# A windowed attention on one core: the maximum's subtraction on another engine, and two steps in another order

## The diff under test

The subtraction of the row maximum moves from VectorE to GpSimd in both halves: there it stands first in the iteration (half 0), and between the two key rotations (half 1). VectorE's `less_max` becomes `limit`, which waits for the earlier subtraction before it overwrites the maxima, and VectorE's second key product `k_cos(p, 1)` moves ahead of `normalise(p, 0)`. On ScalarE the copy of the turned values of half 0 moves ahead of the exponent. On TensorE the projection of the next tile's keys moves from behind the first part of `v_proj(p, 1)` to right behind the transposes of half 0, the last bank of which now stands behind the waits for the tile's inputs.

```diff
 # ScalarE
+                keep_values(p, 0)
                 exp(p, 0)
-                keep_values(p, 0)
                 swap_k(p, 0)
 # GpSimd
+            def less_max(p, h):
+                pool.wait_ge(s["mx"], 2 * p + h + 1)
+                taps = S[:, h, :, :, 0:SPAN].rearrange("p g i k -> p (g i) k")
+                rows = smax[:].rearrange("p (n o) -> p n o", o=1).broadcast_to([P, STRIPS * PER_HALF, SPAN])
+                pool.tensor_tensor(taps, taps, rows, ALU.subtract).then_inc(s["sub"], 1)
...
                     norm.root(pool, p + 1)
+                less_max(p, 0)
                 divide(p, 0)
                 rotate_k(p, 0)
+                less_max(p, 1)
                 rotate_k(p, 1)
 # VectorE
-            def less_max(p, h):
+            def limit(p, h):
...
                 dve.wait_ge(s["limited"], n + 1)
+                after(dve, s["sub"], n)
                 dve.tensor_reduce(smax[:], taps, AX_X, ALU.max).then_inc(s["mx"], 1)
-                dve.wait_ge(s["mx"], n + 1)
-                dve.tensor_tensor(taps, taps, rows(smax), ALU.subtract).then_inc(s["sub"], 1)
...
+                k_cos(p, 1)
                 normalise(p, 0)
-                k_cos(p, 1)
 # TensorE
-                turn(p, 0)
-                pe.wait_ge(s["kcos"], 2 * p + 2)
-                pe.wait_ge(s["ksw"], 4 * p + 4)
+                turn(p, 0, range(BANKS - 1))
                 if before:
                     pe.wait_ge(s["o_ev"], p)
                 if more:
                     pe.wait_ge(s["ctx_in"], 16 * p + 32)
                     pe.wait_ge(s["q_ev"], p + 2)
-                v_proj(p, 1, range(0, 1))
+                turn(p, 0, range(BANKS - 1, BANKS))
                 if more:
                     project_k(p + 1)
-                v_proj(p, 1, range(1, 2))
+                pe.wait_ge(s["kcos"], 2 * p + 2)
+                pe.wait_ge(s["ksw"], 4 * p + 4)
+                v_proj(p, 1, range(0, 2))
```

More of the change, by code:

```diff
@@ L485, in k_cos @@
                                   ALU.mult).then_inc(s["kcos"], 1)
-            def rows(stat):
-                return stat[:].rearrange("p (n o) -> p n o", o=1).broadcast_to([P, STRIPS * PER_HALF, SPAN])
             def taps_of(h):
                 return S[:, h, :, :, 0:SPAN].rearrange("p g i k -> p (g i) k")
-            def less_max(p, h):
+            def limit(p, h):
                 n = 2 * p + h
@@ L541, in body @@
                     gather(p - 1, 0)
-                less_max(p, 0)
+                limit(p, 0)
                 if not before:
@@ L547, in body @@
                     wv_low(dve, range(KT // 2, KT), s["wv_lo_b"])
+                k_cos(p, 1)
                 normalise(p, 0)
-                k_cos(p, 1)
                 if before:
                     gather(p - 1, 1)
-                less_max(p, 1)
+                limit(p, 1)
                 if more:
@@ L620, in score, with turn @@
                 last.then_inc(s["score"], 1)
-            def turn(p, h):
+            def turn(p, h, banks=range(BANKS)):
                 if isinstance(p, int) and p == 0:
@@ L626, in turn @@
                 pe.wait_ge(s["norm"], 2 * p + h + 1)
-                for b in range(BANKS):
+                for b in banks:
                     for g in range(STRIPS):
```

## The program it belongs to

```
q, k, v = pointwise(Wq, x), pointwise(Wk, cond), pointwise(Wv, cond)   # 64 x 64 weights, over channels
k, v = pad(k), pad(v);  idx = arange(T)[:, None] + arange(16)[None, :]
dots = einsum('bhdt,bhdtw->bhtw', qh, k[:, :, idx]) * scale
attn = softmax(dots, axis=-1)                 # over the 16 taps of the window
out  = einsum('bhtw,bhdtw->bhdt', attn, v[:, :, idx])
x = x + tanh(g) * pointwise(Wo, out)
```

## The kernel as it stood

| what | value |
|---|---|
| time, median of three runs | 838.24 us |
| the profiled execution: its own time / its span | 840.08 / 838.3 us |
| busy over the span: TensorE / VectorE / ScalarE / GpSimd | 91% / 69% / 44% / 38% |
| mean granted TensorE clock | 0.981 |
| one tile of the loop: from the attention's (L652) start at 126.83 us to that at 154.87 us | 28.04 us |
| GpSimd: one rotation, its product (L436) and its sum (L440, the shorter ones) | 1.29 and 1.28 us |
| GpSimd: low part of the key weight (L431), root (L139) | 1.28, 0.55 us |
| VectorE: normalisation of a tile (L143), reciprocal (L513), first step of a gather (L527) | 1.50, 0.35, 0.48 us |

### Its profile

One profiled execution on the slowest core, in us unless ns is written; L12 is line 12 of the kernel. 1 busy time (PEld: TensorE's weight loads), 2 busy tenths in 40 slices (PEclk: granted clock), 3 DMA queues, 4 the chain that ended last, 5 costly groups with the idle time before them and its releaser, 6 DMA issues. The chain is left out here.

```text
span 838.3 us, 16814 instructions
## 1 busy us (share of the span) xinstructions
PE 765.2 (91%) x6336; PEld 559.7 (67%) x6336; DVE 575.6 (69%) x992; ACT 368.5 (44%) x726; POOL 317.4 (38%) x245
## 2 busy tenths in 40 slices
PE   5898999899989998789999999899999999999895
PEld 3676667676764456667767767777677677677683
DVE  5887888787853764774774864854945946847866
ACT  6556565656544222353443353343443433533221
POOL 3744744475432322552352433433423423512010
PEclk9899999999999999899999999999999999999997
DMA  7522111211019010021210210310401201100002
GB/s 290 173 85 76 50 50 50 75 50 50 27 52 217 38 50 21 1 77 49 102 51 0 100 50 1 104 46 4 146 0 43 107 0 50 50 0 26 1 1 100
DMA packets 35411, 51.65 MB, mean 62 GB/s; under 512 B 5675, under 2 KB 17963, under 8 KB 35379
## 3 DMA queue, kind: packets, MB, share of 16 engines
q1 hardware_dynamic: 35235, 50.93, 18.5%
q10 hardware_dynamic: 144, 0.29, 0.1%
HBM read 40.73 MB, written 10.49 MB: 61 GB/s over the span
## 5 line engine op out<-in xcount | busy, mean ns | idle before, releaser
L1293 POOL TENSOR_TENSOR g_qsw<-g_qsw,att_sinq 128x512 f32<-128x512 f32 x64 | 82.5, 1293 | 191.6 <-ACT g_qsw L1211 191.6
L88 PE MATMUL att_a_ps<-att_xTh,att_wql 128*128 128x512 f32 x256 | 107.2, 419 | 16.1 <-DVE g_qcos L1342 11.3
L1211 ACT ACTIVATE g_qsw<-att_a_ps 64x512 f32<-64x512 f32 x128 | 75.8, 592 | 99.1 <-PE att_a_ps L88 81.9
L1342 DVE TENSOR_TENSOR g_qcos<-att_a_ps,att_cosq 128x512 f32<-128x512 f32 x64 | 44.1, 690 | 87.5 <-ACT g_qsw L1211 87.4
L88 PE MATMUL att_a_ps<-att_xTl,att_wqh 128*128 128x512 f32 x256 | 100.9, 394 | 0.0
L88 PE MATMUL att_a_ps<-att_xTh,att_wqh 128*128 128x512 f32 x256 | 100.7, 393 | 0.0
L88 PE MATMUL att_a_ps<-g_woh,g_ol 128*128 128x512 f32 x224 | 90.6, 404 | 0.0
L88 PE MATMUL att_a_ps<-g_woh,g_oh 128*128 128x512 f32 x224 | 88.7, 396 | 0.0
L88 PE MATMUL att_a_ps<-g_wol,g_oh 128*128 128x512 f32 x224 | 88.3, 394 | 0.0
L1229 ACT ACTIVATE g_oh<-g_o_ps 128x256 fp32r<-128x256 f32 x128 | 42.2, 381 | 98.3 <-PE g_o_ps L1517 98.0
L1400 DVE SCALAR_TENSOR_TENSOR all_x_all<-att_a_ps,all_small,all_x_all 128x512 f32<-128x512 f32 x64 | 47.9, 748 | 50.9 <-PE att_a_ps L88 50.9
(11 more groups left out here) (185 smaller groups left out, 1634.2 us busy)
## 6 DMA issues: line engine op xcount, KB each, us to landing
att_wq_land<-in_wq SPq DMA_DIRECT2D x8, 1024.0 KB, 6.6
att_wo_land<-in_wo SPq DMA_DIRECT2D x8, 1024.0 KB, 5.3
k_scratch<-a_krot SPq DMA_DIRECT2D x8, 512.0 KB, 2.6
v_scratch<-a_vrow SPq DMA_DIRECT2D x8, 512.0 KB, 3.2
att_kT<-k_scratch SPq DMA_DIRECT2D x8, 512.0 KB, 4.9
att_vr<-v_scratch SPq DMA_DIRECT2D x8, 512.0 KB, 3.4
a_ctx_t<-in_ctx SPq DMA_DIRECT2D x8, 256.0 KB, 2.8
a_land<-in_wk SPq DMA_DIRECT2D x8, 256.0 KB, 3.1
```

The source lines that it names most:

```text
L88: last = pe.matmul(out, w, m, start=(k == 0 and n == 0), stop=(k == k_steps - 1 and n == 2))
L1211: act.activation(qsw[h:h + 64, i % 2], bank("q", i, first)[64 - h:128 - h, :], ACT.Copy)\
L1293: pool.tensor_tensor(t, t, sinq[:].rearrange("p (o q) -> p o q", o=1).broadcast_to([P, D // SEQ, SEQ]), ALU.mult).then_inc(s["qsin"], 1)
L1342: dve.tensor_tensor(qcos[:, i % 2].rearrange(per_seq, q=SEQ), bank("q", i, first)[:].rearrange(per_seq, q=SEQ), cosq[:].rearrange("p (o q) ...
```

## Measured

The kernel needs nearly the same time, 0.44% more.

The changed kernel takes 844.21 us (median of seven runs, 843.19 to 845.97); the kernel before 841.7 us (median of its seven runs, 838.15 to 842.94, among them the three early ones with the median 838.24). The ratio on record, formed from the fast runs, is 1.0044, with a 95% interval from 1.0026 to 1.0062: slower by 0.44%, or about 3.7 us. The quotient of the two medians alone is 1.0030, which lies inside that interval. The profiled execution of the changed kernel took 843.19 us, its span is 841.4 us, its mean granted clock 0.978.

The account below looks back on a forecast made before the run. The prediction took a ring through VectorE and GpSimd, 28.4 us a tile, as the bound: six tiles lose 0.35 us each, the last regain 0.6, about 1.5 us lost in all, giving 839.8 us (8 in 10: 834.5 to 844.5).

Parts of the forecast that it names:

- TensorE's wait for the values' copy: TensorE waiting on ScalarE's copy of the turned values, 8.1 us over seven tiles, 1.16 us each; predicted to go.
- a ring through VectorE and GpSimd: Loop from one second maximum to the next, closed by the two subtractions; estimated 28.4 us a tile, over 28.04 before.
- TensorE's gain: In each tile, the 1.16 us copy wait gone and the 0.47 us padded-keys wait shortened; then waited away again.
- What the last tiles win back: At the end of the tile loop, the last tiles were to regain some 0.6 us.
- Durations of 27.7 us: Mean operation times around the loop through both subtractions: 20.3 us for those counted twice plus 7.4 us for those once.
- handoffs: Passing work between engines around that loop, put at some 0.7 us a tile; overlapping more would close it near 27.2 us.
- the six tiles: Tiles with a normalisation, predicted to lose about 0.35 us each.
- The first tile may lose a little: At the start of the tile loop, a possible small loss, given no size of its own.

## Afterwards

### Why the prediction was right in direction and too small

**The main cause.** The subtractions on GpSimd make the kernel slower: with the new orders alone, and both subtractions back on VectorE, it takes 0.9974 of the time before; with them on GpSimd 1.0044. The difference is 0.70%, or some 5.9 us, and the subtraction of half 1 brings the most of it: with that one alone back on VectorE the ratio is 0.9991, 0.53% or 4.4 us below the changed kernel. On GpSimd it stands ahead of the key rotation, the weight's low part and the root of the next tile's normalisation. The root comes 11.81 us after GpSimd's division of half 0 instead of 11.30, and a tile takes 28.07 us instead of 27.58; in the first tile the root comes 1.4 us later (45.13 us instead of 43.75). The new orders are worth 0.26%, about 2.2 us, and the subtractions take that and 3.7 us more. The 1.0044 is from another session than the other two ratios, but beside those two the changed loop with the first tile's subtractions alone back on VectorE stood at 1.0026, above both.

**What was right.** The forecast said that TensorE's wait for the values' copy would go, that a subtraction on GpSimd would cost 2.72 us, and that a ring through VectorE and GpSimd would give TensorE's gain back as waits at the gather. The wait of 8.1 us went, the subtraction measured 2.72 us, and 9.0 us of waiting for the gather took its place. But the subtractions are not the main source of that wait: with the new orders alone 6.7 of the 9.0 us are there. What the last tiles win back was put at 0.6 us; the last step went from 27.64 to 27.08.

**The ring's size.** Durations of 27.7 us and handoffs of 0.7 were to give 28.4 us a tile. The durations were right; the handoffs are 28.07 - 27.7, under 0.4 us. So the six tiles lose almost nothing where the clock is full, not 0.35 us each, and the 2.1 us that made up the forecast's loss are not there. That the kernel came out slower all the same is in part luck: the loss came from two terms that the sum left near nothing.

**The first tile: the step that failed.** "The first tile may lose a little" was put at next to nothing. In the traces GpSimd's division of half 0 in tile 1 came 3.5 us late (60.41 us for 56.94). The kernels with a part of the change split this: with the new orders alone it came at 58.13 us, with half 0's subtraction on GpSimd as well at 59.03 us, and half 1's subtraction adds the last 1.4 us. Half 0's acts through a neighbour: VectorE's normalisation, beside it, took 2.85 us instead of 0.55 and ended 0.82 us later. Half 1's stands ahead of the root, which the whole change moves from 42.47 to 45.13 us; TensorE then stood 2.19 us for a gather in tile 1. In the loop VectorE and GpSimd, through the ring, have no slack to make up for such a delay. With the first tile's subtractions alone back on VectorE, tile 1's division came 2.2 us earlier, that of the last tile 2.7 us earlier (227.16 us for 229.81), and the ratio was 1.0026 instead of 1.0044, though the two intervals overlap. How much of the 3.5 us every execution has is not known: a second trace of the kernel before entered the loop 2.0 us later than the first, behind a stop of TensorE of 0.88 us that the traces compared here do not have.

**The clock: a term that was not in the sum.** Two steps of the changed kernel took 29 us, with a granted clock of 0.57 in one stretch of 4 us behind a wait of 1.04 us. Both traces of the kernel before show no fall between 50 and 240 us; each of the three traces with the changed loop shows falls in two stretches there, though not always in the same tiles. A step with such a fall takes 0.7 to 1.5 us longer than one without. Falls also help to explain why a tile shorter by 0.5 to 0.6 us brought the two better kernels (half 1's subtraction back, or both) only 0.1% and 0.3%: both had a step of 29 us near 60 us, and both entered the loop later than the kernel before, by 2.1 and 1.2 us. That the waits bring the falls is not shown. The same wait stands in the other tiles too, and the clock fell behind it in two; the kernel before waits longer, 1.16 us a tile at another place, and neither of its traces shows a fall between 50 and 240 us. With the subtractions on GpSimd and the old orders, where the wait is 2.0 us, four steps had the clock at 1.2 GHz for some 7 to 10 us, and the kernel took 1.0334 of the time before.

**What stays open.** How the 3.7 us divide between the first tile and the clock: the runs that put the first tile back (1.0026, and wholly back 1.0017) have intervals that overlap. Whole executions allow an estimate for the clock. The mean granted clock has the median 0.975 in the seven of the changed kernel and 0.979 in 29 of the kernel before, and in both sets the time is some 0.5 us longer for each 0.001 that the clock is lower, which makes some 2 us of the 3.7. It is a tie and not a cause, and in another set of 17 executions of the kernel before it is weak (0.15 us).

### What to carry to other kernels

Work moved to an idle engine is not free if that engine works in order and something small stands behind it that others wait for: here 2.7 us of subtraction went ahead of a 0.55 us root on which the next step of the pace-setting ring waited. Write out the ring from one instruction to its next occurrence (by its durations alone it came within 0.4 us of the measured tile), and then ask where it begins: a delay in the first iteration of a loop without slack is not made up later. Look also at what the moved work will run beside: here a normalisation of 0.55 us took 2.85 us next to it.

### What the runs showed of the hardware

TensorE's granted clock fell to half (1.2 GHz) behind single waits of 0.92 to 1.06 us, in some tiles and not in others, and the step then took 0.7 to 1.5 us more. Behind the waits of 1.16 us in the kernel before it did not fall between 50 and 240 us, so the length of one wait does not tell whether it falls. With waits of 1.7 to 2.0 us in each tile, the steps in which it fell took 2.5 to 4.6 us more than those of 28.9 us. The Trainium skill, "TensorE: Matmul & The Clock Gate", section "What's actually happening", names two states of the clock, 1.2 and 2.4 GHz, and none between them. The trace agrees: there are stretches at exactly 0.50 and 1.00, and values between them where a stretch holds both.

GpSimd and VectorE lengthen each other's operations in some pairs. In the kernel before, VectorE subtracted the maximum alone in the first of these rows, and beside the rotation's sum on GpSimd in the other two:

```profile
135.42 1.73 DVE L504 TENSOR_TENSOR a_S<-a_S,a_smax 128x1504 f32<-128x1504 f32 x1
...
146.97 2.31 DVE L504 TENSOR_TENSOR a_S<-a_S,a_smax 128x1504 f32<-128x1504 f32 x1
...
147.77 2.65 POOL L440 TENSOR_TENSOR a_krot<-a_krot,a_ksw 128x512 f32<-128x512 f32 x1
```

The sum takes 1.28 us where it does not meet the subtraction. In the changed kernel the pair no longer meets, and the sum takes 1.285 us on average. The Trainium skill, "GPSIMD Engine Reference", section "1. Specifications", says that GpSimd shares its SBUF interfaces with VectorE, with contention against VectorE instructions that have two SBUF inputs. The trace agrees with these numbers. The times read as if the two took turns. The subtraction, which began while the rotation's product ran on GpSimd, ended 1.58 us after it (149.28 and 147.70 us), and the sum ended 1.14 us after the subtraction (150.42 us), each near its own length alone. In the changed kernel's first tile the normalisation of 0.55 us ended 0.28 us after GpSimd's subtraction (27.78 and 27.50 us), though it had started 0.16 us behind it. No run tests this reading.

TensorE can stand still about 1 us within a run of matmuls, for nothing that the profile shows, as the loop is entered (0.88 and 1.15 us in two of the eight traces, both times ahead of the last 24 of the 64 score matmuls of a step); the traces do not tell why.
